# First attention: two banks for scores, four for row peaks with one wide maximum

## The edit

Scores now use banks 4 and 5 only, one exponential per head (512 columns) in place of one per two heads. Peaks use banks 0 to 3 in two slots of two banks; one reduction over both banks writes the negated maximum, so the small reduction per head goes. A step's order becomes two scores, two peaks, values (and sums), two scores, two peaks. The projection takes one block in each of steps 2 to 5, ahead of the scores; the last one uses four banks. Two transform matmuls follow each of the first eight peak slots instead of running before all of them.

```diff
-                    wait(sp, S["neg"], U + 1)
+                    wait(sp, S["max"], (U + 1) * SUBS)
                     if U >= UN0:
-                        wait(sp, S["scored"], (U // HPT - QT0 + 1) * 2 * QB)
+                        wait(sp, S["scored"], (U // HPT - QT0 + 1) * EXPS0)
...
-                def peak(U, q, h, after_y=None):
-                    if U >= HEADS:
+                def peaks(n):
+                    if n >= SLOTS0:
                         return
+                    U, q = n // SUBS, n % SUBS
                     b, u = U // (HEADS // BATCH), U % UN0
-                    n = 2 * (U * SUBS + q) + h
-                    if q == 0 and h == 0 and u % HPT == 0:
+                    if q == 0 and u % HPT == 0:
                         wait(pe, S[f"q_loaded{u // HPT}"], 48 * (U // UN0 + 1))
                         if u == 0 and U % (HEADS // BATCH) == 0:
                             wait(pe, S[f"k_loaded{b}"], 48)
-                    if after_y is not None:
-                        wait(pe, S["added"], after_y + h + 1)
                     wait(pe, S["max"], n - 1)
-                    pe.matmul(bank[:, h, :], qp[0:R, u, q * P:(q + 1) * P],
-                              kp[0:R, b, u % KV0, h * CH:(h + 1) * CH], start=True, stop=True).then_inc(S["peaks"], 1)
-                def score(V, s, x):
-                    b = V // (TURNS // BATCH)
-                    wait(pe, S["exps"], 2 * (V * QB + s) + x - 1)
-                    if V == 0 and s == 0 and x == 0:
-                        wait(pe, F["flat"], 4 * (D // CW))
-                    for j in range(2):
-                        U = HPT * V + 2 * x + j
-                        if s == 0:
-                            wait(pe, S[f"shift{U % HPT}"], 64 * (V + 1))
-                        mm = pe.matmul(bank[:, 2 + 2 * x + j, :], kp[0:R + 1, b, U % KV0, s * P:(s + 1) * P],
-                                       qp[0:R + 1, U % UN0, :], start=True, stop=True)
-                    mm.then_inc(S["scored"], 1)
+                    for h in range(2):
+                        mm = pe.matmul(bank[:, 2 * (n % 2) + h, :], qp[0:R, u, q * P:(q + 1) * P],
+                                       kp[0:R, b, u % KV0, h * CH:(h + 1) * CH], start=True, stop=True)
+                    mm.then_inc(S["peaks"], 1)
+                def score(V, s, j):
+                    b, U = V // (TURNS // BATCH), HPT * V + j
+                    wait(pe, S["exps"], HPT * (V * QB + s) + j - 1)
+                    if s == 0:
+                        wait(pe, S[f"shift{j}"], 64 * (V + 1))
+                    pe.matmul(bank[:, 4 + j % 2, :], kp[0:R + 1, b, U % KV0, s * P:(s + 1) * P],
+                              qp[0:R + 1, U % UN0, :], start=True, stop=True).then_inc(S["scored"], 1)
...
-                def project(cc, q, peaks):
+                def project(cc, q, to):
                     if q == 0:
                         wait(pe, S["normed"], KD * (cc + 1))
-                    wait(pe, S["max"], peaks - 1 + q % 2)
                     for k in range(KD):
-                        mm = pe.matmul(bank[:, q % 2, :], oT[:, (KD * cc + k) % (KD + 1), q * P:(q + 1) * P], t["wo"][:, k, :],
+                        mm = pe.matmul(bank[:, to, :], oT[:, (KD * cc + k) % (KD + 1), q * P:(q + 1) * P], t["wo"][:, k, :],
                                        start=(k == 0), stop=(k == KD - 1))
                     mm.then_inc(S["y"], 1)
-                wait(pe, F["given"], 16 * (D // CW))
-                for n in range(4 * (D // CW)):
+                def flatten(n):
+                    if n == 0:
+                        wait(pe, F["given"], 16 * (D // CW))
                     wait(pe, F["flat"], n - 3)
-                    pe.matmul(bank[:, 2 + n % 4, :], had, t["w2"][:, n // 4, 4 * (n % 4):4 * (n % 4) + 4, :],
+                    pe.matmul(bank[:, 4 + n % 4, :], had, t["w2"][:, n // 4, 4 * (n % 4):4 * (n % 4) + 4, :],
                               start=True, stop=True).then_inc(F["raw"], 1)
                 wait(pe, S["const"], 1)
-                for U in range(LEAD):
-                    for q in range(SUBS):
-                        peak(U, q, 0)
-                        peak(U, q, 1)
+                for n in range(LEAD * SUBS):
+                    peaks(n)
+                    if n < 2 * (D // CW):
+                        flatten(2 * n)
+                        flatten(2 * n + 1)
+                wait(pe, F["flat"], 4 * (D // CW))
                 for V in range(TURNS):
                     cc = V // QT0
                     for s in range(QB):
-                        U, q = HPT * V + LEAD + s // 2, s % 2 * 2
-                        last = (V, s - 1) if s else (V - 1, QB - 1)
-                        after_y = None
-                        if cc and V % QT0 == 1 and s % 4 == 0:
-                            for half in range(2):
-                                project(cc - 1, s // 2 + half, min(2 * U * SUBS, 2 * HEADS * SUBS))
-                            after_y = (cc - 1) * SUBS + s // 2
-                        peak(U, q, 0, after_y)
-                        peak(U, q, 1, after_y)
+                        N = V * QB + s
+                        n = 2 * N + LEAD * SUBS
+                        projects = cc and V % QT0 == 1 and 2 <= s < 2 + SUBS
+                        if projects:
+                            wait(pe, S["max"], min(n, SLOTS0) - 1)
+                            project(cc - 1, s - 2, 0)
                         score(V, s, 0)
                         score(V, s, 1)
-                        peak(U, q + 1, 0)
-                        peak(U, q + 1, 1)
-                        if s or V:
-                            values(*last)
-                        N = (V * QB + s) // 2 - 1
-                        if s % 2 and N >= 0:
-                            sums(N)
+                        if not projects:
+                            peaks(n)
+                        if N:
+                            values((N - 1) // QB, (N - 1) % QB)
+                        if s % 2 and N > 1:
+                            sums(N // 2 - 1)
+                        if projects:
+                            wait(pe, S["added"], (cc - 1) * SUBS + s - 1)
+                            peaks(n)
+                        score(V, s, 2)
+                        score(V, s, 3)
+                        peaks(n + 1)
                 values(TURNS - 1, QB - 1)
                 sums(TURNS * QB // 2 - 1)
                 for q in range(SUBS):
-                    if q >= 2:
-                        wait(pe, S["added"], (NC - 1) * SUBS + q - 1)
-                    project(NC - 1, q, 2 * HEADS * SUBS)
+                    project(NC - 1, q, q)
...
-                def maximum(U, q, h):
-                    if U >= HEADS:
+                def maximum(n):
+                    if n >= SLOTS0:
                         return
-                    wait(dve, S["peaks"], 2 * (U * SUBS + q) + h + 1)
-                    dve.reduce_max(mx[:, U % 2, q, h:h + 1], bank[:, h, :], AX.X).then_inc(S["max"], 1)
-                def negate(U):
-                    if U >= HEADS:
-                        return
-                    wait(dve, S["max"], 2 * (U + 1) * SUBS)
-                    wait(dve, S[f"shift{U % HPT}"], 64 * (U // HPT))
-                    dve.tensor_reduce(neg[:, U % HPT, :], mx[:, U % 2, :, :], AX.X, ALU.max,
-                                      negate=True).then_inc(S["neg"], 1)
+                    U, q = n // SUBS, n % SUBS
+                    if q == 0:
+                        wait(dve, S[f"shift{U % HPT}"], 64 * (U // HPT))
+                    wait(dve, S["peaks"], n + 1)
+                    dve.tensor_reduce(neg[:, U % HPT, q:q + 1], bank[:, 2 * (n % 2):2 * (n % 2) + 2, :], AX.XY, ALU.max,
+                                      negate=True).then_inc(S["max"], 1)
...
-                def add(cc, q):
+                def add(cc, q, to):
                     wait(dve, S["y"], cc * SUBS + q + 1)
                     row = X[:, cc * SUBS + q, :]
-                    dve.tensor_tensor(row, row, bank[:, q % 2, :], ALU.add).then_inc(S["added"], 1)
-                for U in range(LEAD):
-                    for q in range(SUBS):
-                        maximum(U, q, 0)
-                        maximum(U, q, 1)
-                    negate(U)
+                    dve.tensor_tensor(row, row, bank[:, to, :], ALU.add).then_inc(S["added"], 1)
+                for n in range(LEAD * SUBS):
+                    maximum(n)
                 for V in range(TURNS):
                     cc = V // QT0
                     for s in range(QB):
-                        U, q = HPT * V + LEAD + s // 2, s % 2 * 2
-                        if cc and V % QT0 == 1 and s % 4 == 0:
-                            for half in range(2):
-                                add(cc - 1, s // 2 + half)
-                        maximum(U, q, 0)
-                        maximum(U, q, 1)
```

(68 more changed lines are left out.)

## The program it belongs to

```python
Q = (x @ W_q).reshape(b, s, N_HEADS, HEAD_DIM).transpose(0, 2, 1, 3)
K = (x @ W_k).reshape(b, s, N_KV_HEADS, HEAD_DIM).transpose(0, 2, 1, 3)
V = (x @ W_v).reshape(b, s, N_KV_HEADS, HEAD_DIM).transpose(0, 2, 1, 3)
Qr = _apply_rope(Q, positions)
...
scores = jnp.einsum('bhqd,bhkd->bhqk', Qr, Kr) / HEAD_DIM ** 0.5
weights = jax.nn.softmax(scores, axis=-1)
out = jnp.einsum('bhqk,bhkd->bhqd', weights, V_rep)
out = out.transpose(0, 2, 1, 3).reshape(b, s, d)
return out @ W_o
...
hidden = fwht(hidden)
out = jnp.einsum('bsh,dh->bsd', hidden, W2)
```

## The kernel as it stood

| what | value |
|---|---|
| time, median of 3 runs | 2762.9 us (2759.66 to 2764.67) |
| profiled execution, span | 2757.8 us |
| TensorE matmul busy, whole span | 2526.8 us (92%) |
| first peak matmul starts / last | 156.6 / 717.2 us |
| 250 to 300 us (steps without projection): busy of PE, DVE, ACT, POOL; granted clock | 48.75, 38.37, 26.67, 43.45 us; 1.00 |
| 350 to 400 us (with projection): the same | 41.96, 23.84, 14.57, 22.95 us; 0.93 |
| weight load of the peaks (L528): waits for a maximum, whole span | 140.6 us in 238 waits |
| projection matmuls: waits for the normalised output of GpSimd (L475), 240 to 700 us, three chunks | 19.4 us |
| GpSimd, adding pairs of probabilities (L468) | 2376 ns a call, two calls in two steps |

### Its profile

The page is one execution under the profiler, slowest core; times in us unless marked ns, Lnnn a source line. Parts: engine busy times, 40 slices in busy tenths (PEclk is TensorE's granted clock), DMA queues, the critical chain, the costliest instruction groups (busy, mean ns, idle before and its releaser), DMA issues. The chain is left out here.

```text
span 2757.8 us, 35900 instructions
## 1 busy us (share of the span) xinstructions
PE 2526.8 (92%) x12212; PEld 1711.0 (62%) x12212; DVE 1757.1 (64%) x4109; ACT 1080.5 (39%) x2566; POOL 1022.2 (37%) x756
## 2 busy tenths in 40 slices
PE   5889989898869999999697999978999979999998
PEld 2334434343348888888575777756777656667886
DVE  4647757575435555555545999956999923335886
ACT  2125535353522333222223777725777721111111
POOL 2217758584911111110003676624445410001442
PEclk9969999999979999999899999999999999999999
DMA  7371211111020000000211101010000078883201
GB/s 252 131 180 24 54 24 40 26 35 31 2 106 16 16 15 15 15 16 1 85 50 54 62 29 28 23 40 24 9 9 16 1 259 295 295 294 93 58 24 62
DMA packets 167335, 193.64 MB, mean 70 GB/s; under 512 B 51982, under 2 KB 114446, under 8 KB 166784
## 3 DMA queue, kind: packets, MB, share of 16 engines
q1 hardware_dynamic: 155648, 178.90, 20.8%
q0 software_dynamic: 11520, 12.64, 1.4%
HBM read 161.95 MB, written 54.53 MB: 78 GB/s over the span
## 5 line engine op out<-in xcount | busy, mean ns | idle before, releaser
L621 DVE TENSOR_REDUCE mx<-bank 128x1 f32<-128x512 f32 x512 | 327.9, 679 | 121.7 <-PE bank L528 115.5
L468 POOL TENSOR_TENSOR probs<-probs 128x1024 f32<-128x1024 f32 x128 | 301.5, 2376 | 211.2 <-PE bank L551 174.0
L679 ACT ACTIVATE probs<-bank 128x1024 f32<-128x1024 f32 x256 | 250.1, 1022 | 271.8 <-PE bank L541 271.8
L1475 POOL TENSOR_SCALAR mix<-mix,sm 128x256 f32<-128x256 f32 (+1 forms) x256 | 232.5, 919 | 175.1 <-DVE sm L1372 174.9
L1415 ACT ACTIVATE ms<-ms,sm 128x256 f32<-128x256 f32 (+1 forms) x512 | 247.6, 486 | 93.9 <-DVE sm L1343 92.9
L528 PE MATMUL bank<-k_parts,q_parts 96*128 96x512 f32 x512 | 219.8, 476 | 7.3 <-DVE X L644 3.3
L528 PEld LDWEIGHTS bank<-k_parts,q_parts 96*128 96x128 f32 x512 | 94.0, 196 | 171.4 <-DVE mx L621 139.1
L855 POOL TENSOR_TENSOR up_lo<-up_raw,up_hi 128x1024 fp32r<-128x1024 f32 x16 | 46.2, 2907 | 401.0 <-ACT up_hi L845 401.0
L1343 DVE CUSTOM_DVE_ANT_0 ms<-bank,misc 128x256 f32<-128x256 f32 (+1 forms) x512 | 184.7, 399 | 2.3
L541 PE MATMUL bank<-q_parts,k_parts 97*128 97x512 f32 x512 | 148.4, 406 | 15.8 <-ACT probs L679 8.9
L925 DVE TENSOR_TENSOR hid<-bank,sg 128x512 f32<-128x512 f32 x64 | 44.2, 691 | 180.2 <-ACT sg L875 180.2
(11 more groups left out here) (221 smaller groups left out, 5863.4 us busy)
## 6 DMA issues: line engine op xcount, KB each, us to landing
ewg<-in_L_ffn_Wg_dram SPq DMA_DIRECT2D x32, 704.0 KB, 6.8
ewu<-in_L_ffn_Wu_dram SPq DMA_DIRECT2D x32, 704.0 KB, 8.0
ewd<-in_L_ffn_Wd_dram SPq DMA_DIRECT2D x32, 512.0 KB, 5.2
q_parts<-qk_dram SPq DMA_DIRECT2D x48, 256.0 KB, 4.4
up_raw<-in_L_ffn_W_dram SPq DMA_DIRECT2D x16, 512.0 KB, 4.1
ewd<-in_L_ffn_Wd_dram SPq DMA_DIRECT2D x32, 192.0 KB, 5.3
qk_dram<-qk_hi SPq DMA_DIRECT2D x4, 1280.0 KB, 5.1
qk_dram<-qk_lo SPq DMA_DIRECT2D x4, 1280.0 KB, 7.2
```

The lines of the kernel that those rows point to most:

```text
L468: pool.tensor_tensor(probs[:, even, half, :], probs[:, even, half, :], probs[:, odd, half, :], ALU.add).then_inc(S["paired"], 1)
L621: dve.reduce_max(mx[:, U % 2, q, h:h + 1], bank[:, h, :], AX.X).then_inc(S["max"], 1)
L679: act.activation(probs[:, s % BUFS, 2 * x:2 * x + 2, :], bank[:, 2 + 2 * x:4 + 2 * x, :], ACT.Exp, scale=scale).then_inc(S["exps"], 1)
L1475: pool.tensor_scalar(mix[:, p % 2, h, 0:w], mix[:, p % 2, h, 0:w], sm[:, p % 3, 8 + h:9 + h], None, ALU.mult).then_inc(S["probs"], 1)
```

## Timing with the edit

Run time stayed within half a per cent, down by 0.23%.

The kernel takes 2755.6 us after the change (median of 11 runs, 2751.64 to 2757.27), against 2761.24 us before in the runs beside them: ratio 0.9977, 95% interval 0.997 to 0.9985. It is faster by 5.6 us; 49 us were forecast. The profiled execution spans 2755.5 us, before 2757.8.

A forecast was written before the change was run, and what follows sets the result against it. TensorE's program order, with its waits for other engines, was taken to set the stage's time. Steps 22 us plus projection 30 less start 3 gave 49 us saved: 2714 us, range 2692 to 2742.

The forecast's parts named there:

- The peaks' wait goes: Second pair of peaks waiting for the first's two maxima, 0.68 us each: removed by two slots and one 1.2 us maximum.
- The scores' new wait: Next step's first scores wait for exponentials of heads 2 and 3 in two banks: about 0.55 us idle per step.
- the named way to slower: Chain score, exponential, score costs 0.6 us a step more than priced, eating both gains: 2790 us; chance of slower 0.06.
- GpSimd nearly bound the step: After the change, GpSimd's work of about 3.2 us a step nearly bounds the forecast mean step of 3.56 us.
- The matmuls need about 3.0 us: TensorE's need in the old 3.73 us step; most of the rest is the second peaks' wait for maxima.
- 22 were to be gained: Steps fall to 3.13 and 3.99 us, mean 3.56: 0.17 us less on 128 steps, 22 us.
- The projection gains some 30 us: Projection spread over steps: 19.4 us wait for GpSimd's product goes, plus clock and idle-time gains; together some 30 us.
- 8 were expected: Projection matmuls at 4.1 us a block, about 3.4 at full clock: some 8 us return.
- 5 were counted: Projection blocks that fill the new idle time before the scores give 5 us more.
- The start costs 3 us: Transform behind the peaks delays the start, its result being stored before the first score: up to 5 us, counted 3.

## Looking back

### Why the prediction was wrong

The main cause: the change is two changes of opposite sign. Spreading the projection over four steps gains about 21 to 25 us; the rest loses about 19 us, because the new wait, TensorE's for ScalarE's exponentials in two score banks, is about 0.5 us a step, and the waits that went in return were only about 0.35 us a step, where the forecast took them for 0.7. The projection's spreading alone made the kernel 2740.3 us (before: 2761.2), the rest of the change alone 2780.5, both together 2755.6.

1. **The peaks' wait goes: right.** In the 95 us from 240 us on, the wait of the peaks' weight loads for a maximum was 26.5 us before and is not among the waits after. The wide maximum takes 1.22 us where 1.2 was estimated.

2. **The scores' new wait: foreseen, and about its size.** The forecast was 0.55 us of new idle time per step; the wait costs about 0.5. The next first score was to go 1.05 us after the second pair's first, and went 1.19 us after it (277.31 to 278.50). With exponentials of half the width (0.38 us each in place of 0.595) and nothing else altered, a step took 3.565 us against 3.99, and the kernel 2707.3 us. That is 0.43 us of the wait; some 0.08 are left there, since the first pair of scores still takes 0.54 us (280.71 to 281.25) where two of the four scores on end in the kernel before take 0.47. With the same work and both peak slots between the two pairs of scores the kernel took 2725.6 us. So the named way to slower, a chain of score and exponential 0.6 us dearer than priced, is not what happened. Nor did GpSimd nearly bound the step: with the half-wide exponentials TensorE's matmuls waited 0.8 us for it from 240 to 700 us.

3. **"The matmuls need about 3.0 us" of the old step's 3.73, most of the rest being the peaks' wait: this is the step that failed.** It priced TensorE at 0.215 us a matmul of 512 columns, so 0.43 us a pair and 0.86 for the values, 2.58 us and 3.44 with sums. The timeline of the kernel before shows more, here in the step from 213.34 to 216.64 us, which begins with its first peaks:

```profile
213.90 1.10 PE L541 MATMUL bank<-q_parts,k_parts 97*128 97x512 f32 x4
...
214.84 0.88 PE L528 MATMUL bank<-k_parts,q_parts 96*128 96x512 f32 x2
...
215.65 1.07 PE L551 MATMUL bank<-probs,v 128*32 128x512 f32 x8
```

From start to start the first peaks take 0.56 us, the four scores 0.94, the second peaks 0.81 and the values 0.99. A last pair before the values that is not held takes 0.56 (281.25 to 281.81 with the half-wide exponentials). So the second peaks' wait is 0.25 us, and the matmuls need 3.05 us, about 3.9 with sums (these add 0.87: 4.00 against 3.13 with the half-wide exponentials), 3.48 on average. Over a whole turn of the kernel before (262.18 to 292.77 us) five of the eight second pairs are held by 0.25 us each. Two first pairs are held by 0.35, where VectorE has a reciprocal to take, and once the scores by 0.78, behind ScalarE's copy of a turn's values. Timeline, one place of each of the last two:

```profile
262.75 0.63 PE L541 MATMUL bank<-q_parts,k_parts 97*128 97x512 f32 x2
263.88 0.74 PE L541 MATMUL bank<-q_parts,k_parts 97*128 97x512 f32 x2 [0.51 <-ACT probs L679]
264.46 0.63 PE L528 MATMUL bank<-k_parts,q_parts 96*128 96x512 f32 x2
...
277.66 1.06 PE L528 MATMUL bank<-k_parts,q_parts 96*128 96x512 f32 x2
278.57 1.08 PE L541 MATMUL bank<-q_parts,k_parts 97*128 97x512 f32 x4
```

That is 30.58 - 8 x 3.48 = 2.7 us of waits in a turn before, about 0.35 a step, where some 0.7 was taken for the peaks alone. The scores' wait that came in their place is 32.08 - 8 x 3.48 = 4.2 us a turn, 0.53 a step. A turn was forecast to become 8 x 0.17 = 1.4 us shorter and grew by 1.5 (30.58 to 32.08). That is 19.5 us over 13 turns, and 6.8 us more in the last two intervals, where few or no peaks are left to wait for and the scores' wait remains: 26 us lost in the steps, where 22 were to be gained.

4. **The projection gains some 30 us: right, inside the whole change.** Over plain turns the three chunks cost 70.6 us before and 41.2 after. TensorE had stood 19.4 us for GpSimd's product; that is gone, as forecast, since two steps later the product is there, though 3.9 us of a wait for VectorE stand in its place. Its matmuls went from 49.5 to 44.1 us over 12 blocks, 5 us where 8 were expected; the granted clock of 350 to 400 us went from 0.93 to 1.00 (before, it was 0.57 from 353 to 361 us, near the lower of its two levels, after TensorE had begun to wait for that product). Alone on the old kernel the spreading gives 20.8 us; undoing it in the new one costs 24.9: a part of the gain comes only with the new idle time before the scores, which the blocks fill. With the half-wide exponentials, which take most of that idle time away, a chunk's projection costs 15.7 us over plain turns against 13.7. Of the 29.4 us gained, 15.5 of waiting and 5 of the matmuls leave some 8 for the rest, where 5 were counted; that the parts made up the forecast sum is partly luck.

5. **The start costs 3 us: the size right, the reason not borne out.** From the first load of keys to the first score it is 57.2 us after (143.75 to 200.98) and 54.3 before (140.96 to 195.26). Yet the transformed weight is stored no later: its first load back goes out 43.1 us after that first load, against 43.4 before. Timeline of the kernel after at that place:

```profile
197.55 2.36 DVE L622 TENSOR_REDUCE neg<-bank 128x1 fp32r<-128x1024 f32 x2 [9.62 <-DMA q_parts<-neg]
198.82 2.35 PE L527 MATMUL bank<-k_parts,q_parts 96*128 96x512 f32 x4 [9.62 <-DVE neg L622]
...
200.98 1.05 PE L537 MATMUL bank<-q_parts,k_parts 97*128 97x512 f32 x2
```

The fifth head's wide maximum writes straight into the first head's place, so it waits for the DMA that reads it, and the peaks behind it stand ahead of the first score in TensorE's program. Before, only the small negating reduction waited there. This is read from the traces; a second place for the maxima was not tried on the chip.

On the price of a matmul, the Trainium skill ("TensorE: Matmul & The Clock Gate", Back-to-back issue gap) gives 512 / 2.4 + 2.5 ns, 216 ns, for isolated matmuls of 512 columns, and about 131 ns a matmul for a stream of them. The trace differs from both: four peaks in one group took 0.93 us, 0.23 each, and pairs 0.47 to 0.57, at a granted clock of 1.00.

### What to carry to other kernels

Banks taken from one stage and given to another move a wait rather than remove it: before the exchange, count for both stages what TensorE has to do between filling a bank and needing it again, and compare it with the other engine's time to empty it (here a pair of scores and a pair of peaks, about 1.04 us, against 0.54 us until ScalarE starts and 0.6 us or 1.1 us for one or two exponentials). Price an engine's need from the distances between the starts of its groups in the trace, and not from a rate for one instruction. Where a change has two parts, run each alone: the small net result hid a gain of 21 us that could be had by itself. The two score banks are no loss in themselves: with both peak slots between the pairs of scores the changed kernel took 2725.6 us, 14.7 us less than the old layout with the projection spread (2740.3).

### What was not expected of the hardware

The matmuls of a step that no other engine holds take 3.05 us where 0.215 us a matmul makes 2.58. Most of the difference lies beside the values. The first pair after them takes 0.57 us (279.67 to 280.24 with the half-wide exponentials), the last before them 0.56 (281.25 to 281.81), and the values themselves 0.99. A pair between other pairs takes 0.47, with its own kind ahead of it (four peaks on end, 275.21 to 276.14, are 0.93) or followed by the other (peaks to scores, 280.24 to 280.71). So a change between scores and peaks by itself shows no cost, and the one more that the new order has explains nothing of the longer step. Why matmuls beside the values take longer is open; no run here varied it.

Of splitting the exponential, ScalarE showed no more than a fixed term: 1022 ns for 1024 columns, 595 for 512 and 381 for 256, so about 168 ns a call and 0.835 ns a column. The Trainium skill ("ScalarE: Activation LUTs", What ACT_TABLE_LOAD costs) states 186 ns and 0.833 ns a column for an immediate scale and bias; the slope agrees, and the fixed term measured here, reading from PSUM, is 18 ns less.
